# Regrouped copies, norms and rotary steps in a four-lane kernel of attention and feed-forward blocks

## What was changed

- In local and causal attention, one ScalarE instruction copies both PSUM banks of the transposed exponentials (2 x 384 columns); VectorE's copy is gone.
- The lanes start five steps apart, and each lane n idles n steps between the Nyström attention and the other blocks, so that they are six apart there.
- Causal scores are computed with the opposite sign, with their bias; the peak is a minimum that ScalarE's exponential takes as its bias directly, and VectorE's negation is gone. ScalarE waits for the peaks of one head at a time.
- The clip of the squared norms and the factor 8 of the query norms move from VectorE to ScalarE (a Relu, and a bias of the exponential). The product of peak and norm in local attention becomes one scalar_tensor_tensor with the factor -1.
- GpSimd's sine, cosine, sum and norm steps each cover both tiles in one instruction; TensorE waits for both tiles before it transposes the first.

```diff
-        def dve_peaks(lane, h, spans, bias, ex, sm):
+        def dve_peaks(lane, h, spans, bias, ex, out, op):
...
-                                                scalar=LOWEST, op0=ALU.add, op1=ALU.max, accum_out=sm[:, 2 * h + i:2 * h + i + 1])
+                                                scalar=LOWEST if op == ALU.max else -LOWEST, op0=ALU.add, op1=op,
+                                                accum_out=out[:, 2 * h + i:2 * h + i + 1])
...
             def turned(rows, name):
+                pe.wait_ge(*at(f"pool.roped_{name}"))
                 for i in range(TPS):
-                    pe.wait_ge(*at(f"pool.roped_{name}{i}"))
...
-            def norm(out, name):
-
-                act.wait_ge(*at("dve.clipped"))
-                act.activation(sm[:, 128:144], sm[:, 16:32], ACT.Ln).then_inc(*did("act.log"))
+            def norm(out, name, log_of_factor):
+
+                act.wait_ge(*at(f"dve.{name}_ss"))
+                act.activation(sm[:, 112:128], sm[:, 16:32], ACT.Relu, bias=least[:, 1:2]).then_inc(*did("act.clipped"))
+                act.wait_ge(*at("act.clipped"))
+                act.activation(sm[:, 128:144], sm[:, 112:128], ACT.Ln, bias=least[:, 0:1]).then_inc(*did("act.log"))
                 act.wait_ge(*at("act.log"))
-                act.activation(out, sm[:, 128:144], ACT.Exp, scale=-0.5).then_inc(*did(f"act.{name}_norm"))
+                act.activation(out, sm[:, 128:144], ACT.Exp, scale=-0.5, bias=log_of_factor).then_inc(*did(f"act.{name}_norm"))
...
-                act.wait_ge(*at("pe.turned0"))
-                act.activation(et[:, 0, :], psum[:, 2 * lane, 0:KEYS], ACT.Copy).then_inc(*did("act.et0"))
+                act.wait_ge(*at("pe.turned1"))
+                act.activation(et, both(lane)[:, :, 0:KEYS], ACT.Copy).then_inc(*did("act.et"))
...
-                mark.then_inc(*did("dve.ss"))
-                dve.wait_ge(*at("dve.ss"))
-                dve.tensor_scalar(sm[:, 16:32], sm[:, 16:32], 1e-24, None, ALU.max).then_inc(*did("dve.clipped"))
+                mark.then_inc(*did(f"dve.{name}_ss"))
...
-            dve.tensor_scalar(sm[:, 112:128], sm[:, 96:112], -8.0, None, ALU.mult)
-            dve.tensor_scalar(sm[:, 48:64], sm[:, 96:112], 8.0, None, ALU.mult).then_inc(*did("dve.q_scaled"))
...
-                dve.tensor_tensor(pair(4), pair(0), minus, ALU.mult).then_inc(*did("dve.negated"))
-                yield
-                yield
-                dve.wait_ge(*at("pe.turned1"))
-                dve.tensor_copy(et[:, 1, :], b1[:, 0:KEYS]).then_inc(*did("dve.et1"))
+                dve.scalar_tensor_tensor(out=pair(4), in0=pair(0), scalar=-1.0, in1=eights, op0=ALU.mult,
+                                         op1=ALU.mult).then_inc(*did("dve.negated"))
+                yield
+                yield
...
             def sined(rows, kind, name):
+                sin = table(2 * kind + 1)
                 for i in range(TPS):
-                    sin = rope[layer][:, 2 * kind + 1, i, :].unsqueeze(1).broadcast_to([P, HEADS_B, HD_B])
                     pool.wait_ge(*at(f"act.{name}{i}"))
-                    if kind:
-                        pool.wait_ge(*at(f"pool.roped_q{i}"))
-                    pool.tensor_tensor(by_head(t2, i)[:, :, 0:hh], by_head(rows, i)[:, :, hh:], sin[:, :, 0:hh], ALU.mult)
-                    pool.tensor_tensor(by_head(t2, i)[:, :, hh:], by_head(rows, i)[:, :, 0:hh], sin[:, :, hh:],
-                                       ALU.mult).then_inc(*did(f"pool.sined{i}"))
+                if kind:
+                    pool.wait_ge(*at("pool.roped_q"))
+                pool.tensor_tensor(by_head2(t2)[:, :, :, 0:hh], by_head2(rows)[:, :, :, hh:], sin[:, :, :, 0:hh], ALU.mult)
+                pool.tensor_tensor(by_head2(t2)[:, :, :, hh:], by_head2(rows)[:, :, :, 0:hh], sin[:, :, :, hh:],
+                                   ALU.mult).then_inc(*did("pool.sined"))
...
             def added(rows, name):
-                for i in range(TPS):
-                    pool.wait_ge(*at(f"pool.cosed{i}"))
-                    pool.tensor_tensor(rows[:, i, :], rows[:, i, :], t2[:, i, :], ALU.add).then_inc(*did(f"pool.{name}{i}"))
+                pool.wait_ge(*at("pool.cosed"))
+                pool.tensor_tensor(rows, rows, t2, ALU.add).then_inc(*did(f"pool.{name}"))
...
-            act.activation(q_t, b1[:, 0:SEQ], ACT.Copy, scale=1.0 / math.sqrt(P)).then_inc(*did("act.q"))
+            act.activation(q_t, b1[:, 0:SEQ], ACT.Copy, scale=-1.0 / math.sqrt(P)).then_inc(*did("act.q"))
...
-                    act.wait_ge(*at("dve.negated"))
                     for h in range(2):
+                        act.wait_ge(*at(f"dve.peak{h}"))
                         for i, (lo, hi) in enumerate(SPANS_C):
                             mark = act.activation(ex[:, h, lo:hi], ex[:, h, lo:hi], ACT.Exp, bias=sm[:, 4 + 2 * h + i:5 + 2 * h + i],
-                                                  scale=1.0)
+                                                  scale=-1.0)
...
-                    act.wait_ge(*at("pe.turned0"))
-                    act.activation(exp_t[:, c, 0, :], b0[:, 0:KEYS], ACT.Copy).then_inc(*did("act.et0"))
+                    act.wait_ge(*at("pe.turned1"))
+                    act.activation(exp_t[:, c, :, :], both(lane)[:, :, 0:KEYS], ACT.Copy).then_inc(*did("act.et"))
...
-                        dve_peaks(lane, h, SPANS_C, c_bias[:, head_of(g, 2 * h + c), :], ex[:, h, :], sm)
-                    dve.wait_ge(*at("dve.peak1"))
-                    dve.tensor_scalar(sm[:, 4:8], sm[:, 0:4], -1.0, None, ALU.mult).then_inc(*did("dve.negated"))
-                    yield
-                    yield
-                    dve.wait_ge(*at("pe.turned1"))
-                    dve.tensor_copy(exp_t[:, c, 1, :], b1[:, 0:KEYS]).then_inc(*did("dve.et1"))
+                        dve_peaks(lane, h, SPANS_C, c_bias[:, head_of(g, 2 * h + c), :], ex[:, h, :], sm[:, 4:8], ALU.min)
+                    yield
+                    yield
                     yield
...
-        def one_after_another(*programs):
-            for program in programs:
-                yield from program
+        def one_after_another(lane, first, second):
+            yield from first
+            yield from idle(lane)
+            yield from second
...
-                    for n in range(LANES)], (0, 6, 12, 18))
+                    for n in range(LANES)], (0, 5, 10, 15))
```

More of the change, by code:

```diff
@@ L106, in bass_four_blocks @@
         eps = sb(top, "eps", [P, 1])
+        least = sb(top, "least", [P, 3])
         pick = sb(top, "pick", [P, 8])
@@ L207, in bass_four_blocks @@
         dve.memset(ones[:, :], 1.0)
+        for column, value in enumerate((1e-24, -1e-24, math.log(8.0))):
+            dve.memset(least[:, column:column + 1], value)
         for n in range(LANES):
@@ L889, in pe_local @@
                 yield
-                pe.wait_ge(*at("act.et0"))
-                pe.wait_ge(*at("dve.et1"))
+                pe.wait_ge(*at("act.et"))
                 for h in range(2):
@@ L950, in act_local @@
             yield
-            norm(sm[:, 96:112], "q")
+            norm(sm[:, 48:64], "q", least[:, 2:3])
             squared(x_k, "k")
@@ L957, in act_local @@
             yield
-            norm(sm[:, 32:48], "k")
+            norm(sm[:, 32:48], "k", 0.0)
             turned(q_turn, "q")
@@ L1018, in dve_local @@
             turned(k_turn, "k")
-            dve.wait_ge(*at("dve.q_scaled"))
             yield
@@ L1023, in dve_local @@
                     dve.wait_ge(*at(f"pe.scored{h}"))
-                    dve_peaks(lane, h, SPANS_B, band, ex[:, h, :], sm)
-                minus = sm[:, 112:128].rearrange("p (i h) -> p h i", i=TPS)[:, 2 * c:2 * c + 2, :]
+                    dve_peaks(lane, h, SPANS_B, band, ex[:, h, :], sm, ALU.max)
+                eights = sm[:, 48:64].rearrange("p (i h) -> p h i", i=TPS)[:, 2 * c:2 * c + 2, :]
                 pair = lambda lo: sm[:, lo:lo + 4].rearrange("p (h i) -> p h i", h=2)
                 dve.wait_ge(*at("dve.peak1"))
-                dve.tensor_tensor(pair(4), pair(0), minus, ALU.mult).then_inc(*did("dve.negated"))
+                dve.scalar_tensor_tensor(out=pair(4), in0=pair(0), scalar=-1.0, in1=eights, op0=ALU.mult,
+                                         op1=ALU.mult).then_inc(*did("dve.negated"))
                 yield
                 yield
-                dve.wait_ge(*at("pe.turned1"))
-                dve.tensor_copy(et[:, 1, :], b1[:, 0:KEYS]).then_inc(*did("dve.et1"))
                 yield
@@ L1051, in pool_local @@
             sm = small[lane]
-            by_head = lambda t, i: t[:, i, :].rearrange("p (h d) -> p h d", d=HD_B)
             hh = HD_B // 2
@@ L1055, in pool_local @@
             pool.wait_ge(tables, layer + 1)
+            by_head2 = lambda t: t.rearrange("p i (h d) -> p i h d", d=HD_B)
+            table = lambda k: rope[layer][:, k, :, :].unsqueeze(2).broadcast_to([P, TPS, HEADS_B, HD_B])
             def sined(rows, kind, name):
```

(40 more changed lines are left out.)

## What the kernel has to compute

```python
# local attention, per layer
q = l2norm(q) * qs                     # t / clip(norm(t), 1e-12)
k = l2norm(k) * ksc
q, k = rotary_xpos(q, k)               # q * cos * scale + rotate_half(q) * sin * scale, k with 1 / scale
sim = einsum('bhwid,bhwjd->bhwij', bq * 8.0, bk)
sim = where(mask, -finfo.max, sim)     # band of 64 keys
out = einsum('bhwij,bhwjd->bhwid', softmax(sim), bv)
# causal attention: softmax(q k / sqrt(128) + m_h * (key - query), masked above the diagonal) v
```

## Where the time went without the edit

| what | value |
|---|---|
| time, median of 3 (lowest to highest) | 3228.56 us (3217.59 to 3237.88) |
| the profiled execution: time, span | 3220.5 us, 3219.2 us |
| mean granted TensorE clock | 0.927 of full speed |
| busy: TensorE, VectorE, ScalarE, GpSimd | 2781.9, 2155.1, 1854.9, 1266.5 us |

### Its profile

One profiled execution on the slowest core, in us unless ns is written; L12 is line 12 of the kernel. 1 busy time (PEld: TensorE's weight loads), 2 busy tenths in 40 slices (PEclk: granted clock), 3 DMA queues, 4 the chain that ended last, 5 costly groups with the idle time before them and its releaser, 6 DMA issues.

```text
span 3219.2 us, 58905 instructions
## 1 busy us (share of the span) xinstructions
PE 2781.9 (86%) x21827; PEld 2206.4 (69%) x21827; DVE 2155.1 (67%) x6794; ACT 1854.9 (58%) x4758; POOL 1266.5 (39%) x1316
## 2 busy tenths in 40 slices
PE   4769999999999999999789876998869987699986
PEld 2348888888888888888577654776547675476754
DVE  4336666666666666666777678676687767876675
ACT  4644444454445454444567665776656766567664
POOL 2433443344334433344845107461055810458100
PEclk9869999999999999999899888998879999799997
DMA  4220000000000000000000000000000000000000
GB/s 152 103 86 11 15 18 14 11 14 14 14 14 14 15 14 11 14 8 1 1 1 1 1 5 11 1 1 1 1 11 4 1 1 1 11 4 1 1 1 7
DMA packets 40926, 49.40 MB, mean 15 GB/s; under 512 B 4416, under 2 KB 35264, under 8 KB 40640
## 3 DMA queue, kind: packets, MB, share of 16 engines
q1 hardware_dynamic: 40640, 45.64, 4.3%
HBM read 26.75 MB, written 18.87 MB: 14 GB/s over the span
## 4 chain that ended last, share of the span: by engine, by line
PE 61%; DVE 21%; ACT 5%; POOL 5%; issue 2%; POOLq 0%; DVEq 0%
PE psum L482 9%; PE psum L487 8%; PE psum L841 5%; DVE work L812 4%; PE psum L1240 3%; POOL work L704 3%; PE psum L1129 3%; PE psum L878 2%; PE psum L896 2%; PE psum L445 2%; PE psum L911 2%; PE psum L474 2%; DVE work L635 2%; PE psum L887 2%; PE psum L453 2%
## 5 line engine op out<-in xcount | busy, mean ns | idle before, releaser
L704 POOL TENSOR_TENSOR work<-work 128x544 f32<-128x544 f32 (+1 forms) x384 | 442.7, 1164 | 794.9 <-DVE work L635 794.9
L482 PE MATMUL psum<-work 128*128 128x136 f32 x3072 | 413.6, 286 | 0.2 <-DVE work L641 0.2
L487 PE MATMUL psum<-work 128*128 128x136 f32 x3072 | 406.1, 283 | 4.2 <-DVE work L635 4.2
L482 PEld LDWEIGHTS psum<-work 128*128 128x128 f32 x3072 | 380.9, 194 | 30.0 <-issue 29.3
L487 PEld LDWEIGHTS psum<-work 128*128 128x128 f32 x3072 | 374.6, 191 | 38.1 <-issue 28.5
L574 ACT ACTIVATE work<-work 128x544 f32<-128x544 f32 (+1 forms) x320 | 181.7, 579 | 348.0 <-DVE work L641 346.4
L635 DVE SCALAR_TENSOR_TENSOR work<-work,psum 128x544 f32<-128x544 f32 x384 | 275.2, 720 | 112.3 <-PE psum L482 108.2
L641 DVE SCALAR_TENSOR_TENSOR work<-psum,work 128x544 f32<-128x544 f32 x320 | 230.0, 722 | 112.9 <-PE psum L487 70.3
L841 PE MATMUL psum<-b_wqkv,feat 128*128 128x512 f32 x384 | 211.4, 678 | 40.2 <-ACT work L927 36.0
L970 ACT ACTIVATE work<-work,small 128x128 f32<-128x128 f32 (+1 forms) x512 | 223.6, 512 | 33.9 <-DVE small L1028 33.0
L812 DVE CUSTOM_DVE_ANT_0 work<-psum,c_bias 128x128 f32<-128x128 f32 (+1 forms) x512 | 152.4, 354 | 94.1 <-PE psum L1240 93.1
(11 more groups left out here) (233 smaller groups left out, 6385.6 us busy)
## 6 DMA issues: line engine op xcount, KB each, us to landing
kern<-k_turn SPq DMA_DIRECT2D x32, 512.0 KB, 2.6
k_turn<-kern SPq DMA_DIRECT2D x64, 256.0 KB, 2.9
stream<-in_x SPq DMA_DIRECT2D x4, 512.0 KB, 6.2
x<-in_x SPq DMA_DIRECT2D x16, 128.0 KB, 2.4
out<-stream SPq DMA_DIRECT2D x16, 128.0 KB, 1.9
b_wqkv<-in_b_wqkv SPq DMA_DIRECT2D x2, 768.0 KB, 4.7
f_w<-in_f_w SPq DMA_DIRECT2D x2, 341.0 KB, 5.5
b_rope<-in_b_rope SPq DMA_DIRECT2D x2, 256.0 KB, 4.1
```

The costliest lines, as they stand in the source:

```text
L482: mm = pe.matmul(out_of(j), st[:, j, 0:P], st[:, j, :], start=True, stop=True)
L487: mm = pe.matmul(out_of(j), diff[:, j, 0:P], diff[:, j, :], start=True, stop=True)
L704: pool.tensor_tensor(lin[:, :, columns], part[:, :, columns], diff[:, :, columns], ALU.subtract).then_inc(*did("pool.lin"))
```

## A guess before measuring

TensorE was taken to bound the first stage, with the change acting mainly in the last 1819 us. Recovering 60 us of TensorE's 295 us idle there gave 3228.6 - 60 = about 3169 us, range 3100 to 3240 us.

## On the chip

| | time, median | lowest to highest |
|---|---|---|
| before | 3225.41 us (6 runs) | 3217.59 to 3237.88 us |
| after | 3135.56 us (6 runs) | 3131.66 to 3138.95 us |

A forecast was written before the change was run, and what follows sets the result against it.

The forecast's parts named there:

- The lane distance: In the first (Nyström) stage, bounded by TensorE with slices at 9: the new distance gives or takes only some ten microseconds.
- 60 us of TensorE's idle time behind the stage: In the last 1819 us, TensorE stands idle for 295 us; 60 us of that was taken as recovered.
- Some 240 us were to leave VectorE: Behind the stage: 256 copies (141 us), 64 clips (45 us), scalings and causal negations leave VectorE, some 240 us in all.
- ScalarE's double copy: Behind the stage: the copy takes 0.82 us, 0.33 us more than its half, so ScalarE gains 84 us.
- part of TensorE's wait to pass to it: TensorE's copy waits, 34.7 us for the second causal one: the later, longer single copy passes part to ScalarE.
- Nine merged pairs: GpSimd: about 0.2 us of each instruction is fixed; pairs merged in 32 layer passes save about 60 us of its time.
- strongest way to the other side: Doubled GpSimd instructions hold VectorE's steps twice as long; a late ScalarE copy costs 0.3 us in 256 steps, 77 us: about 3245 us.

## Review

### Why the time came out near the forecast, and the reasons did not

The forecast was 3169 us, 60 us less, with a range of 3100 to 3240 us; measured were 3135.6 us, 90 us less.

The main cause of the measured 90 us is the lanes' distance in the Nyström stage. With the starts five instead of six steps apart and nothing else changed, the kernel took 3166.4 us, 62 us less; with everything else and not the distance, 3186.0 us, 42 us less. The two add up to 104 us, 14 us more than both bring together; where these 14 us go is open.

- **The lane distance was to give or take only some ten microseconds, since TensorE's slices read 9 almost throughout: this step failed.** It took busy slices for a saturated engine. In 1160 us of the stage TensorE was busy for 1110 us before and 1118 us after, yet it did 4.4% more products; the busy time of one product fell from 110 to 106 ns. With one GpSimd step moved forward, TensorE was busy for 1132 us of the same stretch and did 2.4% more products than before, fewer than at distance five. The waits before its weight loads, 151 us before in the list of waits, showed that there was room, but not how much: they fell to 123 us with distance five and to 126 us with the moved step, for 62 and 35 us of the kernel's time.
- **What the distance takes away.** The inverse gives GpSimd a subtraction in every second step. At distance six, these fall in the same steps for all lanes, and GpSimd's queries for the next scores queue behind them. Moving those queries one step earlier, at distance six, brought 35 us; on top of distance five it brought 6 us. So this queue is some 23 us of the 62 by the products done in the stage, and 29 us by the kernel's times: between a third and a half. Starts 0, 5, 12 and 17 brought 58 us, so the earlier start of the last lane is not what counts; that it is the odd distance between neighbours agrees with both spacings, though no even distance but six was run. The rest, over 30 us, goes with the halved wait of VectorE for the subtractions (31.8 to 16.1 us in 1160 us) and with the vanished wait for a sequence's first queries (24.5 to 0.5 us); the latter is a chain through four engines, as it stayed when VectorE made those queries. How the rest divides was not isolated. TensorE's granted clock went from 0.99 to 1.00 in the same stretch, which could account for some 12 us at most (an estimate, 1% of 1160 us).
- **60 us of TensorE's idle time behind the stage were to be recovered: the term was mis-sized.** The other parts brought 42 us. It is a balance of a larger gain and a loss.
- **Some 240 us were to leave VectorE: 171 us did.** The instructions went as counted, but small steps that stayed got longer: the layer norm's scaling from a mean of 390 to 634 ns, the product of peak and norm (a scalar_tensor_tensor now, with the same median of 165 ns) from 365 to 482 ns. Only part of this is the merge of GpSimd's rotary steps: with them tile by tile the means were still 534 and 411 ns, and 198 us were gone from VectorE.
- **ScalarE's double copy was to take 0.82 us, and part of TensorE's wait to pass to it: right.** It took 804 ns, and TensorE's causal waits have ScalarE's copy at the other end, 29.8 and 29.4 us. With the copies split again the kernel took 3151.6 us: the single copy is worth 16 us.
- **Nine merged pairs were to save GpSimd about 60 us: 42 us of GpSimd's time went, and the merge cost 36 us of the kernel's.** With the rotary steps by tile, and all else as changed, it took 3099.7 us. The prediction named a loss by the merge only in its strongest way to the other side, as VectorE's small steps held twice as long; together with a late ScalarE copy it put that at 77 us and left it out of the sum. The sign was right, and the longer holds are seen, the longest scaling going from 1.4 to 2.5 us, but their total does not set the cost: with only the last rotary steps by tile, VectorE's busy time fell by 28 us, as with all of them by tile (27 us), and the kernel took 3129.9 us, only 6 us less. In that kernel TensorE also waits tile by tile, so its wait for the whole pair is no more than a small part. The other 30 us come with the sine and cosine steps. A merged sine step waits for ScalarE's copies of both tiles, and GpSimd stood idle for them for 116.8 us merged, 96.2 us with the last steps by tile, and 72.1 us with all by tile. Whether it is this later start or where VectorE is held that costs the 30 us is open. The norms on ScalarE and the negative scores were not run alone; distance five with all parts but the merge (3099.7 us) stands 67 us below distance five alone, of which the copy explains 16 us and these and what the parts give each other the rest.

So the total was near by luck: a gain of 62 us was taken for some ten at most, and a loss of 36 us was left out of the sum, two errors of opposite sign.

### What to carry to other kernels

Where several lanes share in-order queues and each has work in every second step, try them an odd number of steps apart. Look for room in the waits before the weight loads, not in TensorE's busy slices, and measure what it brings: here these waits fell by 28 and by 25 us, and the kernel's time by 62 and by 35 us. Before merging GpSimd instructions to save their fixed cost, look at what each would then have to wait for, and at VectorE's steps beside them: the merge of nine pairs, which saves 175 ns where it joins two steps of 1.27 us, cost 36 us in all, while taking the copies off VectorE paid 16 us. Take a change that bundles five parts apart before keeping it; this one is 36 us faster without one of them.

### What the runs showed of the hardware

A VectorE instruction of four elements took from 163 to 2167 ns, with a median of 165 ns (in after; the product of peak and norm). Each of the 44, of 128, that took over 1.5 times the median overlaps a GpSimd instruction:

```profile
L1029 DVE SCALAR_TENSOR_TENSOR small<-small x128: 163/165/2167, 1505.7 to 2957.9; 128x4 f32<-128x4 f32 x128
```

From 100 to 200 us all kernels are in the landmark stage, whose code is the same in all of them. In each of the eleven profiles TensorE did 426 products there, in 69.8 to 70.6 us of busy time, while the granted clock lay between 0.53 and 1.00. It was 0.69 in the profile of before and 1.00 in that of after:

```profile
100.00:200.00 100.00, 69.78 (x426) 30.23 (x426) 38.61 (x123) 60.87 (x325) 48.13 (x48) 0.69 0.27 106
```

```profile
100.00:200.00 100.00, 70.63 (x426) 30.63 (x426) 38.62 (x123) 59.96 (x320) 47.91 (x48) 1.00 0.27 106
```

So in this stage, where TensorE is busy for 70% of the time, the granted clock of a profile says nothing of how much gets done.
